# Four placement changes in a fused four-layer conditional kernel: a weight load, a bias chain, two products and two copies

## The chip, the cores and the metric

The kernel runs on one core of one Trainium2 chip. The metric is the device time of one execution in microseconds (us), over all engines of that core. TensorE multiplies matrices into PSUM, VectorE (DVE) and ScalarE (ACT) do the elementwise work, and SyncE (SP) and GpSimd (POOL) issue nearly all the DMAs that bring weights from DRAM.

## The reference

Four layers follow each other, and each adds its result to x (4 batches of 512 rows and 256 columns, float32). Condensed:

```python
x = x + L0(x, c)   # gated MLP of 1024: top-2 of 8 experts per batch, plus one shared MLP
x = x + L1(x, c)   # one expert per batch (argmax), hidden 512, with biases, silu(up) * gate
x = x + L2(x, c)   # x @ (sum_g c[b,g] * weight[g] * mask).T + bias
x = x + L3(x, c)   # x @ W_base.T + b_base + 2 * sum_e c[b,e] * (x @ As[e].T) @ Bs[e].T
```

`L0` is `gelu(x @ gate) * (x @ up) @ down` for each chosen expert, weighted. `L2` and `L3` are linear in x, so for each batch both, with their residual additions, come down to one 256x256 matrix and one row of biases.

## The kernel before

**Precision.** Every float32 product is made from three matmuls: each operand is split into a rounded high part (ScalarE, `ACT.Copy`) and the rest (VectorE, `subtract`), and TensorE adds high·high, high·low and low·high. So each new block of weights costs one ScalarE and one VectorE instruction of 128x768 before TensorE may use it (`split`, line 690 on ScalarE and line 1000 on VectorE).

**Order.** All five engines follow one order that is written out by hand, batch after batch. A batch has 16 or 18 *own* units `i` of 128 hidden columns. A unit is a gate-and-up product of 12 matmuls of 512 columns into `bank_a` and `bank_b`, the activation on ScalarE (line 703), the multiplication on VectorE (line 1011, or 1009 and 1013), the high part (711), the low part (1019), and a down product of 6 matmuls (lines 1702, 1703, 1706). TensorE does the down product of unit `i - 1` behind the gate-and-up product of unit `i`. Batches 0 and 2 end in *joint* units, in which the shared MLP of two batches is done together (`pair_unit`). `second()` is batch 1: at `i = 4` it also does the four chunks of layer 1 for batch 0 (`l1_chunks`, with `beside_first_l1` for what VectorE does beside them), at `i = 5` the sum `x2`, and from `i = 7` on VectorE gathers the matrix `a2` of the next batch in eleven steps.

**The folded matrix.** For each batch, `c_product` makes the layer 3 part, `a2` is the layer 2 part, and `ca_product` multiplies them; `CA_PLACE` says at which unit of batch 1 that stands. `x4` applies the result, and `output` adds the bias row and writes `out_sb`. `c_product(1)` in unit 11 waits for both halves of `output(1)` (`out_ready`), since it writes the same PSUM.

**The bias chain.** `bias_base`, `bias_lora` and `bias_columns` on VectorE make a column of biases per batch. POOL then writes it to DRAM with 4-byte elements (`bias_rows`, line 654), waits for that, and reads it back as rows for all partitions (`bias_all`, line 657). `output(1)` waits for that read (`bias_rows_in`) in VectorE's unit 10.

**SP's queue.** SP issues the pieces of layer 0's weights (two units each, 768 KB, in the order of `PIECE_ORDER`) into three slots, and between them the layer 1 weights: `first_l1(n)` loads one of `W_gate`, `W_down`, `W_up` (n = 0, 1, 2) in four DMAs of 128 KB, with elements of 128 bytes. All DMAs of SP go through one hardware queue and move their packets in the order of issue. Unit 12 of batch 0 is the first unit of piece `("own", 0, 12)`. In unit 10, ScalarE's order is `activate`, `split(0, 12)`, `hidden_hi(10)`.

**Copies of x.** Two ScalarE copies of 128x512 (`x0_copied`) keep batch 0's transposed x for the joint units.

Of the kernel before, what the change touches and what calls it, by code (L numbers as in the profile page):

```python
# [10 lines left out]
ACT = mybir.ActivationFunctionType  # L11
# [8 lines left out]
KD = D // P  # L20
# [44 lines left out]
SUMS_LO_AT = {0: 11, 2: 5}  # L65

C_PLACE = {0: 10, 1: 11, 2: 1, 3: 3}
CA_PLACE = {7: 0, 14: 1}
CA_LAST = 13
CA_HI_AT = {7: 0, 15: 1}  # L70
CA_LO_AT = {8: 0, 17: 1}
# [6 lines left out]
X2_SUM = {1: 5, 2: 5}  # L78
X2_PLACE = {1: 5, 2: 4}
XSUM_SECOND = 12  # L80
BIAS_BASE_IN = 5
X0_COPY_AT = 1
TURN_REST_LO_AT = {0: 2, 3: 3}
TURN_REST_AT = 1
L1_TURN = {13: 0, 14: 1, 15: 2, 16: 3}
# [104 lines left out]
def build(nc, t):  # L190
    ctx = ExitStack()
    with ctx:
# [108 lines left out]
        tail = ctx.enter_context(nc.psum_tensor("tail", [P, KD, S], F32))  # L301
# [168 lines left out]
        def _(sp):  # L470
# [73 lines left out]
            def first_l1(n):  # L544
                sp.wait_ge(*((l3_turn, 2), (l3_lo, 1))[n % 2])
                load_l1(sp.value_load(chosen[0:1, 2:3], min_val=0, max_val=E - 1), *l1_weights[n])
# [11 lines left out]
            for j, (kind, b, c) in enumerate(PIECE_ORDER):  # L558
                if j == 0:
                    continue  # L560
                own_skill = c - (SHARED if b < JOINT else 0)
                if kind == "own" and own_skill >= 0 and own_skill % MLP_CHUNKS == 0:
                    rows = skill_rows(b, own_skill // MLP_CHUNKS)
                load_piece(j, *(rows if kind == "own" and own_skill >= 0 else shared))
                if (kind, b, c) == ("own", 0, 4):
                    load_x(1)
                if (kind, b, c) == ("joint", 0, 2):
                    first_l1(0)
                if (kind, b, c) == ("joint", 0, 4):
                    first_l1(1)  # L570
                    first_l1(2)
                if (kind, b, c) == ("own", 1, 6):
                    sp.wait_ge(turn_f, 3 * C1)
                    load_x(2)
                    load_x(3)
                if (kind, b, c) in (("own", 1, 12), ("own", 2, 6), ("own", 3, 2)):
                    later_l1(b)
# [90 lines left out]
        def _(act):  # L668
# [36 lines left out]
            def hidden_hi(b, n):  # L705
                g = hiddens_before(b) + n
                act.wait_ge(hid_ready, g + 1)
                wait(act, down_done, same_tile_before(g) + 1)
                if g - 1 in JOINT_TO.values():
                    act.wait_ge(pair_down, 2 * units_before(b))  # L710
                nc.scalar.activation(hid_hi[:, tile_of(g)], hid[:, tile_of(g)], ACT.Copy).then_inc(hid_hi_ready, 1)  # L711
# [157 lines left out]
            def first_head():  # L869
                for i in range(UNIT_AT[0]):  # L870
                    activate(0, i, ACT.Gelu_apprx_tanh)
                    if i == 0:
                        hidden_hi(0, i)
                    if i + SPLIT_AHEAD <= UNIT_AT[0]:
                        split(0, i + SPLIT_AHEAD)
                    if i:
                        hidden_hi(0, i)
                    if 0 <= i - X0_COPY_AT < KD:
                        k = i - X0_COPY_AT
                        nc.scalar.activation(out_pair[:, k], tail[:, k, :], ACT.Copy).then_inc(x0_copied, 1)  # L880
                    if i == X1_HI_AT:
                        later_x_hi(1)
                    if i == L3_HI_AT:
                        l3_operand_hi()
                    if i in T_HI_AT:
                        combined_hi(0, T_HI_AT[i])
                    if i == MAIN_AT:
                        pair_main_hi(0, 0)
                    if i == SUMS_AT[0] + 1:
                        pair_sums_hi(0, 0)  # L890
                    if i == SUMS_LO_AT[0]:
                        weights_split_hi(c3_hi, c3[:, :], (weights_f, 1))
# [103 lines left out]
        def _(dve):  # L996
# [53 lines left out]
            def beside_first_l1(c):  # L1050

                for n_step in A_BESIDE_FIRST.get(c, ()):
                    a2_step_n(0, n_step)
                if c == 1:
                    x_turn_blocks(2)
                elif c == 2:
                    later_x_lo(2)
                    weights_split_lo(0, 2, a2_hi, a2_lo, a2[:, :])
                elif c == 3:
                    x_turn_blocks(3)  # L1060
                    bias_lora()
                    bias_columns()

            def stage_bias1(b):

# [318 lines left out]
            def second():  # L1384
                b = 1
                for i in range(OWN[b]):
                    n = hidden_of(b, i)
                    if i == 0:
                        pair_hidden_lo(0, UNITS[0] - 1, 0)
                        pair_hidden_lo(0, UNITS[0] - 1, 1)  # L1390
                    if i == SHARED:
                        dve.wait_ge(mine_staged, b + 1)
                    hidden(b, n, weight=mine[:, skill_of(b, i):skill_of(b, i) + 1] if i >= SHARED else None)
                    if i + SPLIT_AHEAD < OWN[b]:
                        split(b, i + SPLIT_AHEAD)
                    else:
                        split(JOINT, i + SPLIT_AHEAD - OWN[b])
                    hidden_lo(b, n)
                    if i == 0:
                        stage_mine(b)  # L1400
                        stage_bias1(b)
                        x_sum(0)
                    if i in TURN_REST_LO_AT:
                        turn_chunk_lo(0, TURN_REST_LO_AT[i])
                    if i == TURN_REST_AT:
                        turn_chunk(0, C1 - 1)
                    if i == X1_PLACE:
                        x1(b)
                    for step_n in A_FIRST.get(i, ()):
                        a2_step_n(0, step_n)  # L1410
                    if i == L1_PLACE[b]:
                        l1_chunks(b, n + 1)
                    if i == X2_SUM[b]:
                        x2(b, hidden_of(b, L1_PLACE[b]) + C1)
                        residual_lo(b, 1)
                    if i == X2_SUM[b] + 1:
                        later_x_lo(3)
                    if i in CA_LO_AT:
                        weights_split_lo(CA_LO_AT[i], 3, ca_hi, ca_lo, out0[:, 1, :])
                    if i == OUT_PLACE[b] + 1:  # L1420
                        output(b)
                    if i == C_PLACE[b]:
                        c3_sum(b)
                    if i == C_PLACE[b] + 1:
                        weights_split_lo(b, 1, c3_hi, c3_lo, c3[:, :])
                    if i == A_SECOND_SPLIT:
                        weights_split_lo(b, 2, a2_hi, a2_lo, a2[:, :])
                    for step_n in A_SECOND.get(i, ()):
                        a2_step_n(b, step_n)
                    if i == XSUM_SECOND:  # L1430
                        x_sum(b)
                    if i in L1_TURN_LO:
                        turn_chunk_lo(b, L1_TURN_LO[i])
                    if i in L1_TURN:
                        turn_chunk(b, L1_TURN[i])
# [69 lines left out]
            def pair_unit(b, m):  # L1505
# [26 lines left out]
                if m in PAIR_TURN[b]:  # L1532
                    turn_chunk(b, PAIR_TURN[b][m])
                hidden(b, n, weight=mine[:, 1:2])
                if unit == BIAS_BASE_IN:
                    bias_base()
                dve.wait_ge(pair_product, PRODUCTS * unit + 7)
                dve.wait_ge(pair_copy, COPIES * unit + 2)
                nc.vector.tensor_tensor(low_sum, bank_y[b][:, :], low_sum, ALU.add).then_inc(pair_sum, 1)
# [135 lines left out]
        def _(pe):  # L1675
# [234 lines left out]
            def second():  # L1910
                b = 1
                for i in range(OWN[b]):
                    if i == 1:
                        pe.wait_ge(pair_gelu, 2 * UNITS[0])
                        pe.wait_ge(pair_sum, 3 * UNITS[0])
                    l0_gate_up(b, i)
                    if i in CA_PLACE:
                        ca_product(CA_PLACE[i])
                    if i == 0:
                        l0_down(0, OWN[0] - 1)  # L1920
                    elif i == X2_PLACE[b]:
                        l1_down(b, C1 - 1, hidden_of(b, L1_PLACE[b]) + C1)
                    else:
                        if i == 1:
                            pair_down_of(0, UNITS[0] - 1, 0)
                            pair_down_of(0, UNITS[0] - 1, 1)
                        l0_down(b, i - 1)
                    if i == L1_PLACE[b]:
                        l1_chunks(b, i)
                    if i == OUT_PLACE[b]:  # L1930
                        x4(b)
                    if i == C_PLACE[b]:
                        c_product(b)
# [166 lines left out]
```

## Time and profile before

| what | value |
|---|---|
| time, median of 3 runs | 485.32 us (484.22 to 486.73) |
| the profiled execution's own time | 485.32 us |
| its span, first to last instruction | 483.7 us |
| TensorE busy | 477.0 us, 99% |
| VectorE busy | 396.3 us, 82% |
| ScalarE busy | 274.5 us, 57% |
| SP's DMA queue, share of the 16 DMA engines | 36.1% |

The profiled execution is the median one, and 1.6 us of its time lie outside the span. TensorE is never idle for long: a 512-column matmul starts every 0.23 us. The chain that ended last is nevertheless carried by SP's DMA issues for 9% of the span and by VectorE for 5%. Times of the rows are counted from the start of the span.

### The profile page before, as it was taken

The page shows a single profiled execution, that of the slowest core. Times are in us where ns is not written, and L with a number is a line of the kernel's source. Part 1 is how long each engine was busy: PE and PEld are TensorE (multiplying, and loading weights), DVE is VectorE, ACT ScalarE, POOL GpSimd, SP SyncE. Part 2 cuts the span into 40 slices and gives each one's busy share as a digit, 9 for nine tenths or more (in the row PEclk, how much of TensorE's full clock was granted, in tenths as well). Part 3 has the DMA queues.
Part 4 walks back from the last instruction along what each step waited for, and adds up shares of the span by engine and source line. Part 5 has one row for each costly group of instructions (what it writes and reads, how often), then busy time and mean ns, then how long its engine had stood idle before and what let it go on. Part 6 is the DMA issues. An engine that isn't in the chain of part 4 may idle for free.

```text
span 483.7 us, 6830 instructions
## 1 busy us (share of the span) xinstructions
PE 477.0 (99%) x2166; PEld 393.4 (81%) x2166; DVE 396.3 (82%) x699; ACT 274.5 (57%) x453; POOL 33.8 (7%) x56
## 2 busy tenths in 40 slices
PE   9999999999999999989999999999999999999997
PEld 7778877888888888778888888888888888888886
DVE  7679988887987898599988989888887799965455
ACT  5547586766555563356546556676765365544432
POOL 0913200000000010200000020000000100000000
PEclk9999999999999999999999999999999999999999
DMA  5979972403254048942481043404049323000002
GB/s 163 194 223 259 203 119 77 131 17 115 67 92 126 0 9 178 234 127 78 125 143 47 2 125 116 130 2 130 1 106 192 97 65 119 13 2 0 0 1 87
DMA packets 112908, 47.33 MB, mean 98 GB/s; under 512 B 66457, under 2 KB 111641, under 8 KB 112873
## 3 DMA queue, kind: packets, MB, share of 16 engines
q1 hardware_dynamic: 109728, 41.30, 36.1%
q0 software_dynamic: 2560, 5.21, 4.3%
q10 hardware_dynamic: 584, 0.39, 0.3%
q8 instruction: 17, 0.28, 0.2%
q14 instruction: 19, 0.15, 0.1%
HBM read 44.79 MB, written 2.10 MB: 97 GB/s over the span
## 4 chain that ended last, share of the span: by engine, by line
PE 81%; SPq 9%; DVE 5%; DMA 2%; issue 2%; ACT 1%; DVEq 0%; ACTq 0%
PE bank_a L1679 6%; PE bank_a L1678 6%; PE bank_a L1680 6%; PE bank_b L1679 6%; PE bank_b L1680 6%; PE bank_b L1678 6%; SPq L512 4%; PE out L1702 3%; PE out L1706 3%; PE out L1703 3%; PE tail L1703 3%; PE tail L1706 3%; PE tail L1702 3%; PE bank_a L1945 3%; PE bank_a L1946 3%; PE bank_a L1947 3%
## 5 line engine op out<-in xcount | busy, mean ns | idle before, releaser
L711 ACT ACTIVATE hid_hi<-hid 128x512 fp32r<-128x512 f32 x84 | 53.0, 631 | 81.5 <-DVE hid L1011 49.3
L1019 DVE TENSOR_TENSOR hid_lo<-hid,hid_hi 128x512 fp32r<-128x512 f32 x84 | 57.7, 687 | 17.5 <-ACT hid_hi L711 17.5
L1011 DVE SCALAR_TENSOR_TENSOR hid<-bank_b,mine,hid 128x512 f32<-128x512 f32 x64 | 47.5, 742 | 15.7 <-PE bank_b L1680 14.3
L703 ACT ACTIVATE hid<-bank_a 128x512 f32<-128x512 f32 x68 | 40.2, 591 | 31.3 <-PE bank_a L1680 30.4
L1000 DVE TENSOR_TENSOR res_lo<-raw,res_hi 128x768 fp32r<-128x768 f32 x36 | 34.3, 952 | 8.4 <-ACT res_hi L690 8.4
L690 ACT ACTIVATE res_hi<-raw 128x768 fp32r<-128x768 f32 x36 | 30.2, 840 | 10.8 <-DMA raw<-in_L_cond_skill_down 10.7
L1000 DVE TENSOR_TENSOR w_lo<-raw,w_hi 128x768 fp32r<-128x768 f32 x30 | 28.5, 950 | 3.2 <-ACT w_hi L690 3.2
L1678 PE MATMUL bank_a<-x_hi,res_hi 128*128 128x512 f32 x74 | 28.9, 390 | 0.0
L1679 PE MATMUL bank_a<-x_lo,res_hi 128*128 128x512 f32 x74 | 28.8, 390 | 0.0
L1678 PE MATMUL bank_b<-x_hi,res_hi 128*128 128x512 f32 x74 | 28.8, 389 | 0.0
L1680 PE MATMUL bank_b<-x_hi,res_lo 128*128 128x512 f32 x74 | 28.8, 389 | 0.0
L1680 PE MATMUL bank_a<-x_hi,res_lo 128*128 128x512 f32 x74 | 28.8, 389 | 0.0
L1679 PE MATMUL bank_b<-x_lo,res_hi 128*128 128x512 f32 x74 | 28.8, 389 | 0.0
L690 ACT ACTIVATE w_hi<-raw 128x768 fp32r<-128x768 f32 x30 | 25.1, 838 | 4.1 <-DMA raw<-in_L_cond_skill_down 4.1
L1679 PE MATMUL bank_a<-x_lo,w_hi 128*128 128x512 f32 x60 | 23.4, 390 | 0.0
L1678 PE MATMUL bank_a<-x_hi,w_hi 128*128 128x512 f32 x60 | 23.4, 390 | 0.0
L1680 PE MATMUL bank_b<-x_hi,w_lo 128*128 128x512 f32 x60 | 23.3, 389 | 0.0
L1680 PE MATMUL bank_a<-x_hi,w_lo 128*128 128x512 f32 x60 | 23.3, 389 | 0.0
L1678 PE MATMUL bank_b<-x_hi,w_hi 128*128 128x512 f32 x60 | 23.3, 389 | 0.0
L1679 PE MATMUL bank_b<-x_lo,w_hi 128*128 128x512 f32 x60 | 23.3, 389 | 0.0
L1945 PE MATMUL bank_a<-x_hi,w_hi 128*128 128x512 f32 x56 | 22.1, 395 | 0.1
L828 ACT ACTIVATE c<-bank_a 128x512 f32<-128x512 f32 x14 | 8.4, 598 | 23.7 <-PE bank_a L1947 23.7
(356 smaller groups left out, 1320.9 us busy)
## 6 DMA issues: line engine op xcount, KB each, us to landing
raw<-in_L_cond_skill_down SPq DMA_DIRECT2D x64, 128.0 KB, 3.4
raw<-in_L_cond_skill_gate SPq DMA_DIRECT2D x31, 256.0 KB, 3.1
raw<-in_L_cond_skill_up SPq DMA_DIRECT2D x31, 256.0 KB, 3.4
raw<-in_L_cond_shared_down SPq DMA_DIRECT2D x18, 128.0 KB, 3.7
raw<-in_L_cond_shared_gate SPq DMA_DIRECT2D x8, 256.0 KB, 3.5
raw<-in_L_cond_shared_up SPq DMA_DIRECT2D x8, 256.0 KB, 3.8
raw_gate<-in_L_cond_W_gate SPq DMA_DIRECT2D x16, 128.0 KB, 3.4
early<-in_L_cond_weight POOLq DMA_DIRECT2D x2, 1024.0 KB, 8.1
```

The costliest lines, as they stand in the source:

```text
L690: nc.scalar.activation(split_slots(b, i)[0], own_raw(b, i), ACT.Copy).then_inc(split_hi, 1)
L703: nc.scalar.activation(hid[:, tile_of(g)], bank_a[tile_of(g)][:, :], func, **kw).then_inc(act_ready, 1)
L711: nc.scalar.activation(hid_hi[:, tile_of(g)], hid[:, tile_of(g)], ACT.Copy).then_inc(hid_hi_ready, 1)
L1000: nc.vector.tensor_tensor(lo, own_raw(b, i), hi.bitcast(F32), ALU.subtract).then_inc(split_lo, 1)
L1011: ins = nc.vector.scalar_tensor_tensor(tile, bank, weight, tile, ALU.mult, ALU.mult)
L1019: nc.vector.tensor_tensor(hid_lo[:, tile], hid[:, tile], hid_hi[:, tile].bitcast(F32), ALU.subtract).then_inc(hid_lo_ready, 1)
L1678: nc.tensor.matmul(out, w_hi_, v_hi, start=start, stop=False)
L1679: nc.tensor.matmul(out, w_hi_, v_lo, start=False, stop=False)
L1680: return nc.tensor.matmul(out, w_lo_, v_hi, start=False, stop=stop)
L1702: nc.tensor.matmul(banks[:, j, :], hi[:, 4 + j], hid_hi[:, tile], start=start, stop=False)
L1703: nc.tensor.matmul(banks[:, j, :], lo[:, 4 + j], hid_hi[:, tile], start=False, stop=False)
L1945: nc.tensor.matmul(bank[:, :], w, v_hi, start=begin, stop=False, skip_group_check=not begin)
```

## The change

Four placements change, and no arithmetic does.

1. In SP's queue, `first_l1(2)` (the four `W_up` DMAs) moves from behind piece `("joint", 0, 4)` and `W_down` to directly behind `W_gate`, ahead of piece `("own", 0, 12)`.
2. `bias_base` leaves the last joint unit of batch 0 and stands where `bias_lora` and `bias_columns` stood, beside the fourth layer 1 chunk of batch 1; these two move to units 6 and 7 of batch 1.
3. `ca_product(0)` moves from behind the gate-and-up product of unit 7 to behind the down product that follows unit 6's. `ca_product(1)` stays in unit 14 but moves from ahead of that unit's down product to behind it.
4. Both copies of batch 0's x are made in unit 0, ahead of the splits of units 2 and 3, instead of one each at the ends of units 1 and 2.

```diff
-CA_PLACE = {7: 0, 14: 1}
+CA_PLACE = {6: 0, 14: 1}
...
-BIAS_BASE_IN = 5
-X0_COPY_AT = 1
+BIAS_LORA_AT = 6
+BIAS_AT = 7
...
                 if (kind, b, c) == ("joint", 0, 2):
                     first_l1(0)
+                    first_l1(2)
                 if (kind, b, c) == ("joint", 0, 4):
                     first_l1(1)
-                    first_l1(2)
...
                     if i == 0:
                         hidden_hi(0, i)
+                        for k in range(KD):
+                            nc.scalar.activation(out_pair[:, k], tail[:, k, :], ACT.Copy).then_inc(x0_copied, 1)
...
-                    if 0 <= i - X0_COPY_AT < KD:
-                        k = i - X0_COPY_AT
-                        nc.scalar.activation(out_pair[:, k], tail[:, k, :], ACT.Copy).then_inc(x0_copied, 1)
...
                     x_turn_blocks(3)
-                    bias_lora()
-                    bias_columns()
+                    bias_base()
...
+                    if i == BIAS_LORA_AT:
+                        bias_lora()
+                    if i == BIAS_AT:
+                        bias_columns()
...
-                if unit == BIAS_BASE_IN:
-                    bias_base()
...
                     l0_gate_up(b, i)
-                    if i in CA_PLACE:
-                        ca_product(CA_PLACE[i])
...
                     if i == L1_PLACE[b]:
                         l1_chunks(b, i)
+                    if i in CA_PLACE:
+                        ca_product(CA_PLACE[i])
```

On SP, between the layer 1 gate weights of batch 0 and the piece of unit 12 (`raw<-in_L_cond_skill_gate` is its first DMA), the difference of the two orders begins so; L546 reads the expert's number:

```order
 L512 DMA raw_gate<-in_L_cond_W_gate 32x32x32
+L546 TENSOR_LOAD chosen [waits l3_turn]
+L546 ISA x2
+L512 ISA
+L512 DMA raw_up<-in_L_cond_W_up 32x32x32
...
 L485 ISA [waits split_lo]
 L485 DMA raw<-in_L_cond_skill_gate 128x2x256
```

Four DMAs of `W_up`, 512 KB in all, now stand in the queue ahead of the piece.

On VectorE, in batch 1 from the fourth layer 1 chunk to unit 5, the order before was (L1227 turns batch 3's x, L1271 to L1279 are `bias_lora` and `bias_columns`):

```order
L1227 STREAM_TRANSPOSE out_sb<-raw_gate 128x1024 [waits x_in3]
L1271 TENSOR_TENSOR bias_all<-bias_all 128x256 [waits u3_in]
L1272 TENSOR_REDUCE bias_all<-bias_all 128x16 [waits prep_step]
L1277 TENSOR_TENSOR bias_all<-bias_all,picks 128x64 [waits prep_step]
L1278 TENSOR_REDUCE bias_cols<-bias_all 128x8 [waits prep_step]
L1279 SCALAR_TENSOR_TENSOR bias_cols<-bias_cols,base_b 128x8 [waits prep_step]
L1011 SCALAR_TENSOR_TENSOR hid<-bank_b,mine,hid 128x512 [waits b_ready,act_ready]
```

In the changed kernel, in the same batch from the end of unit 6 to the first step of `a2` in unit 7 (L1232 is the low part of batch 3's x, and all VectorE lines are one or two lower):

```order
L1232 TENSOR_TENSOR x_lo<-out_sb,x_hi 128x2x512 [waits x_hi_ready,x_turn]
L1269 TENSOR_TENSOR bias_all<-bias_all 128x256 [waits u3_in]
L1270 TENSOR_REDUCE bias_all<-bias_all 128x16 [waits prep_step]
L1010 SCALAR_TENSOR_TENSOR hid<-bank_b,mine,hid 128x512 [waits b_ready,act_ready,prep_step]
L999 TENSOR_TENSOR w_lo<-raw,w_hi 128x768 [waits split_hi]
L1018 TENSOR_TENSOR hid_lo<-hid,hid_hi 128x512 [waits hid_hi_ready]
L1275 TENSOR_TENSOR bias_all<-bias_all,picks 128x64
L1276 TENSOR_REDUCE bias_cols<-bias_all 128x8 [waits prep_step]
L1277 SCALAR_TENSOR_TENSOR bias_cols<-bias_cols,base_b 128x8 [waits prep_step]
L1077 TENSOR_SCALAR a<-early,picks 128x512 [waits tail_free,w2_in,a2_step]
```

The last instruction of the bias chain stood ahead of unit 5's multiplication and now stands behind unit 7's low part.

## Rows read from the trace of the kernel before

**Rows 1.** The page's first part: busy time, share of the span, instructions.

```profile
PE 477.0 (99%) x2166; PEld 393.4 (81%) x2166; DVE 396.3 (82%) x699; ACT 274.5 (57%) x453; POOL 33.8 (7%) x56
```

**Rows 2.** Waits of TensorE: in total, times, longest.

```profile
PE out L1678 <- DVE a_lo L1102: 1.5, 1, 1.5
...
PE tail L1702 <- ACT hid_hi L711: 0.8, 1, 0.8
```

**Rows 3.** Timeline of SP's queue, batch 0: start, duration, instruction.

```profile
36.96 3.38 SPq L512 DMA_DIRECT2D raw_gate<-in_L_cond_W_gate  x4
41.77 2.75 SPq L485 DMA_DIRECT2D raw<-in_L_cond_skill_gate  x1
...
60.44 7.82 SPq L512 DMA_DIRECT2D raw_up<-in_L_cond_W_up  x4
```

**Rows 4.** Stretches: length, busy PE, PEld, DVE, ACT, POOL, clock, DMA share, GB/s.

```profile
38.00:41.00 3.00, 3.00 (x14) 2.48 (x14) 2.54 (x9) 2.92 (x6) 2.30 (x3) 1.00 0.94 157
41.00:47.00 6.00, 6.00 (x28) 4.97 (x27) 6.00 (x11) 5.75 (x12) 1.69 (x3) 1.00 0.99 331
...
49.00:52.00 3.00, 3.00 (x18) 2.59 (x17) 2.90 (x7) 1.69 (x4) 2.12 (x3) 1.00 1.15 305
```

**Rows 5.** Timeline of ScalarE in units 10 and 11 of batch 0.

```profile
52.30 0.85 ACT L690 ACTIVATE res_hi<-raw 128x768 fp32r<-128x768 f32 x1 [1.61 <-DMA raw<-in_L_cond_skill_down]
53.21 0.63 ACT L711 ACTIVATE hid_hi<-hid 128x512 fp32r<-128x512 f32 x1
...
56.97 0.63 ACT L711 ACTIVATE hid_hi<-hid 128x512 fp32r<-128x512 f32 x1 [2.12 <-DVE hid L1011]
```

**Rows 6.** Timeline of TensorE: down products of units 10 and 11.

```profile
55.13 0.39 PE L1702 MATMUL out<-hid_hi,w_hi 128*128 128x512 f32 x1
...
57.86 0.40 PE L1702 MATMUL out<-hid_hi,w_hi 128*128 128x512 f32 x1
```

**Rows 7.** Timeline of VectorE: the two halves of the bias work, in their old places.

```profile
122.68 0.41 DVE L1261 CUSTOM_DVE_ANT_0 bias_all<-base_nat,bias_all 128x256 f32<-128x256 f32 x1
...
123.99 0.69 DVE L1539 TENSOR_TENSOR xs<-bank_b,xs 128x512 f32<-128x512 f32 x1
...
167.53 0.38 DVE L1271 TENSOR_TENSOR bias_all<-bias_all 128x256 f32<-128x256 f32 x1
...
168.40 0.23 DVE L1277 TENSOR_TENSOR bias_all<-bias_all,picks 128x64 f32<-128x64 f32 x1
...
169.00 0.74 DVE L1011 SCALAR_TENSOR_TENSOR hid<-bank_b,mine,hid 128x512 f32<-128x512 f32 x1
```

**Rows 8.** Timeline of POOL: the bias write and the read behind it.

```profile
169.37 1.52 POOL L654 DMA_DIRECT2D bias_rows<-bias_cols  x2 [105.58 <-DVE bias_cols L1279]
181.15 0.56 POOL L657 DMA_DIRECT2D bias_all<-bias_rows  x1 [10.26 <-DMA bias_rows<-bias_cols]
```

**Rows 9.** DMA issues between 165 and 205 us: count, size, median to landing.

```profile
bias_all<-bias_rows POOLq DMA_DIRECT2D x1, 512.0 KB, 8.6
...
out_x<-out_sb POOLq DMA_DIRECT2D x1, 512.0 KB, 4.7
bias_rows<-bias_cols POOLq DMA_DIRECT2D x2, 2.0 KB, 10.1
bias_raw<-in_L_cond_b_up POOLq DMA_DIRECT2D x1, 2.0 KB, 4.3
```

**Rows 10.** Stretch behind the bias write, columns as in rows 4.

```profile
173.00:176.00 3.00, 3.00 (x20) 2.69 (x19) 2.26 (x4) 2.92 (x6) 0.00 (x0) 1.00 0.22 13
```

**Rows 11.** Timeline of VectorE in batch 1: `x2`, first step of `a2`, unit 10, `output(1)`.

```profile
171.13 1.40 DVE L1131 SCALAR_TENSOR_TENSOR xs<-out,bias,xs 128x512 f32<-128x512 f32 x2
...
180.14 0.48 DVE L1079 TENSOR_SCALAR a<-early,picks 128x512 f32<-128x512 f32 x1
...
191.71 0.75 DVE L1011 SCALAR_TENSOR_TENSOR hid<-bank_b,mine,hid 128x512 f32<-128x512 f32 x1 [1.76 <-PE bank_b L1680]
...
193.85 1.28 DVE L1138 TENSOR_TENSOR out_sb<-out,bias_all 128x512 f32<-128x512 f32 x2
```

**Rows 12.** Timeline of TensorE: gate-and-up of unit 7, `c_product(1)`.

```profile
172.05 0.39 PE L1678 MATMUL bank_a<-x_hi,w_hi 128*128 128x512 f32 x1
...
196.88 0.28 PE L1678 MATMUL out<-b_y_hi,a_hi 128*128 128x256 f32 x1
```

**Rows 13.** Timeline of ScalarE, batch 1: the split of unit 14.

```profile
203.95 0.84 ACT L690 ACTIVATE res_hi<-raw 128x768 fp32r<-128x768 f32 x1 [4.17 <-DMA raw<-in_L_cond_skill_down]
```

## The prediction, made before the changed kernel ran

> **What bounds the kernel now.** I read the page's busy times first: TensorE is busy for 477.0 of 483.7 us [rows 1]. Nothing that is merely hidden work can pay; a placement pays only if it takes a stall of TensorE away, and costs only if it makes one. So the second view is TensorE's waits. Away from the first ten and last ten microseconds, there are two that matter, 0.8 us for a high part and 1.5 us for `a_lo`, together 2.3 us [rows 2]. Both lie near 205 and 210 us in batch 1. The reader should see how little there is to win: 2.3 us of 485, 0.5%, about what a measurement of this kernel can tell from no change. The third view is the timeline backwards from these waits. ScalarE stood 4.17 us until the piece of unit 14 had landed [rows 13]. That piece was late because SP's loads had hardly moved since POOL's write of the bias columns: 13 GB/s behind it, with one core's whole traffic queued [rows 10]. The question for each edit is then what it does to TensorE's slack at the two places where DMA is late already.
>
> **Edit 1, W_up ahead of the piece of unit 12.** Before, this piece starts to be issued at 41.77 and its first DMA takes 2.75 us to issue, so the queue is full [rows 3]. The DMA engines are busy for 0.94 to 1.15 of every stretch from 38 to 52 us [rows 4]; there is no idle time in which another 512 KB could go. With the 128-byte elements of layer 1 weights the queue moves 157 GB/s (the first line of [rows 4]), so W_up in front costs the piece 0.512 MB / 157 GB/s, or 3.3 us. Three other loads of POOL, which came behind the piece, now fall beside it; I add 1.1 us for them (256 KB and more at the 305 GB/s of the last line), 4.4 us in all, with bounds of 3.3 and 7 (the long W_up issue of 7.82 us at 60.44 shows how slow the queue can be after 55 us [rows 3]). ScalarE already waits 1.61 us for that piece, until 52.30 [rows 5]. Queued behind this wait on ScalarE is the high part of unit 10 (53.21, done at 53.84), for which TensorE comes at 55.13: a slack of 1.3 us. The high part of unit 11 is done at 57.60, TensorE comes at 57.86: a slack of 0.26 us [rows 5, 6]. So of 4.4 us about 4.1 reach TensorE. What W_up gains by coming 20 us earlier is hidden: it is first read in batch 0's joint units, after 76 us. The loads behind its old place come earlier, which I put at nothing, since TensorE shows no wait there. **Term: +4.1 us, bounds +3 and +6.7.**
>
> **Edit 2, the bias chain.** In the joint unit 1.31 us go (122.68 to 123.99), and there TensorE had no wait: nothing is won. Beside the layer 1 chunk 1.47 us (167.53 to 169.00) give way to the same 1.31, so unit 5 starts 0.16 us earlier. In unit 6 `bias_lora` adds 0.87 (167.53 to 168.40), in unit 7 `bias_columns` adds 0.60 (168.40 to 169.00) [rows 7]. VectorE's first `a2` step, at 180.14, follows these directly [rows 11], so with -0.16 + 0.87 + 0.60 the columns are ready at about 181.4, 12.4 us later than at 169.0. VectorE has that back by unit 10, where it stood 1.76 us idle. But POOL's DMAs go with them. Before, from the columns to the issue of the read took 181.15 - 169.00 = 12.1 us [rows 7, 8], and the read 8.6 [rows 9]: landed at 189.8, four microseconds ahead of `output(1)` at 193.85 [rows 11]. Now the read is issued at 181.4 + 12.1 = 193.5. For its time the bounds are 4.7 us (the store of the same 512 KB) and 8.6 (its own) [rows 9]; I take 7, nearer its own, since it will again meet the loads that the write held back. It lands at 200.5, `output(1)` ends 1.3 us later at 201.8, and `c_product(1)`, for which TensorE came at 196.88 [rows 12], waits until then. Behind VectorE's wait are queued an `a2` step and the multiplication of unit 11, for which TensorE comes later than for `c_product`. **TensorE loses 4.9 us here, bounds 2.6 and 6.5.** The piece of unit 14 is then no longer late: SP can issue layer 1's weights before the write, and TensorE and ScalarE come later.
>
> On the write: rows show 10.1 us from issue to landing for 2 KB of 4-byte elements [rows 9]. The Trainium skill, "DMA: Bandwidth & Descriptors", section on the anatomy of one DMA, gives about 2.0 us fixed plus the bytes over 436 GB/s. By that figure, as an estimate, write and read would take about 2 and 3 us, and the chain would be in time. The trace disagrees with it for this DMA.
>
> **Edit 3, the products.** `ca_product(1)` behind the down product comes 6 matmuls of 0.227 us later, 1.4 us, which alone would take the 1.5 us wait of rows 2 away but for 0.1. With edit 2 the work after TensorE's long wait has caught up too, so both waits, 2.3 us, go. **Term: -2.3 us.** `ca_product(0)` now stands at 172.05, right behind unit 5's down product [rows 12], and needs `x2`, done at 172.53 [rows 11]; with -0.16 it waits 0.3 to 0.5 us. As edit 2's wait ends at a time that DMA sets, this is swallowed: nothing.
>
> **Edit 4, the copies.** Two ScalarE copies of some 0.5 us each stand ahead of unit 2's split and may hold TensorE by up to 0.8 us near 13 us; a DMA sets ScalarE's time again a few microseconds later, so I take 0, bounds -0.3 and +0.5.
>
> **Sum.** 485.3 (the profiled execution, which is also the median) + 4.1 + 4.9 - 2.3 = 492.0 us. With all low bounds 488.3, with all high ones 496.7.
>
> **The rivals.**
> (a) *The bias chain comes in time.* If the write lands as the small loads of POOL do (4.3 us) and the read as the store (4.7) [rows 9], it is there by about 192 and VectorE never waits. For it: both rows are from the same stretch. Against: the only write of this kind took 10.1. Then only edit 1 costs: 485.3 + 4.1 - 2.3 = 487.1, range 486 to 489.
> (b) *The piece of unit 12 comes in time*, because W_up drains beside POOL's big load. For it: 331 GB/s flow from 41 to 47 us. Against: the DMA engines' share is 0.99 then [rows 4], so that nothing is left. Then 485.3 + 4.9 - 2.3 = 487.9, range 485.5 to 489.5.
> (c) *Faster.* Both (a) and (b): the one mechanism is that DMA queues hold nobody, and edit 3's 2.3 us stand alone: 483.0, with the 0.3 of edit 4 482.7. It decides where W_up delays the piece by less than the 0.26 us of slack and the read lands before 194.
> (d) *TensorE's clock falls.* Two waits of over 3 us are new to this kernel, whose granted clock is 1.00 in all stretches shown. At the lower of its two levels a matmul takes twice its time; if each wait is followed by some 3 us of work at that level, 1.5 us are lost for each: 495. The Trainium skill, "TensorE: Matmul & The Clock Gate", section on why this matters for your kernels, warns that idle gaps between bursts put the array back to the lower clock; the two present waits are too short to show it.
> (e) *Nothing happens*: the two new stalls are each under 1 us and balance what goes, 485.3.
>
> **How the numbers follow.** Forecast 0.52; (a) 0.13; (b) 0.11; (c) 0.09; (d) 0.09; (e) 0.06. The time is the forecast's, 492.0; its own range is 488.3 to 496.7. The overall range runs from 485.0, which leaves out (c), to 497.0, which takes in (d). Faster by over 0.5% means under 482.9 and slower over 487.7. Of (c) two thirds are faster, 0.06; the same are the rest of (c), (e), most of (a) and half of (b), 0.22; slower 0.72.
>
> **What would show it.** In the changed kernel: ScalarE's wait for the piece of unit 12 in unit 10 grows from 1.6 to about 6 us, and TensorE shows waits of about 3 and 1 us for high parts between 55 and 62 us. VectorE waits some 6 us for `bias_all` before `output(1)`, and TensorE some 5 us for the second half of it before `c_product(1)`. The waits of rows 2 are gone, and the piece of unit 14 no longer holds ScalarE. The prediction is wrong if the piece of unit 12 lands less than 1 us later than before, or if the write of the bias columns lands in under 5 us.

## The result, and the profile after

The changed kernel took 504.31 us (median of 4 runs, 503.10 to 504.75) against 484.77 (483.55 to 486.73) for the kernel before beside it: ratio 1.0395, 95% interval 1.0354 to 1.0436. Its profiled execution took 500.07 us, span 498.4; it is the shortest of this kernel's executions. The forecast was 492.0 with a range to 497.0: the sign is right, the size is not. 19.5 us were lost where 6.7 were expected.

The page's first part and its clock row, which answer to [rows 1]:

```profile
PE 479.7 (96%) x2166; PEld 397.2 (80%) x2166; DVE 396.5 (80%) x699; ACT 275.1 (55%) x453; POOL 33.7 (7%) x56
...
PEclk9999969999999999989999999999999999999999
```

There are as many instructions as before, and the busy times agree within 4 us. So most of the 15 us between the two profiled executions is idle time of TensorE; its own busy time grew by 2.7 us. The clock row has two dips, near 65 us and near 215 us.

Waits of TensorE (total, times, longest), beside [rows 2]:

```profile
PE out L1702 <- ACT hid_hi L711: 9.8, 1, 9.8
PE out L1678 <- DVE out_sb L1136: 3.8, 1, 3.8
...
PE bank_a L1678 <- DVE w_lo L999: 0.4, 1, 0.4
PE out L1678 <- DVE xs L1129: 0.3, 1, 0.3
```

The two waits of [rows 2] that edit 3 was to remove are gone. In their place stand one of 9.8 us, one of 3.8, and two small ones that edits 4 and 3 make (`only_4` and `only_3` below show each alone).

**The first wait.** SP's queue (start, duration), beside [rows 3]:

```profile
38.68 11.51 SPq L512 DMA_DIRECT2D raw_up<-in_L_cond_W_up  x4
50.37 1.53 SPq L485 DMA_DIRECT2D raw<-in_L_cond_skill_gate  x1
...
52.60 1.38 SPq L488 DMA_DIRECT2D raw<-in_L_cond_skill_down  x2
```

SP is busy issuing W_up for 11.5 us, where the sum allowed 3.3, and the piece of unit 12 is issued from 50.37 on. Between 50 and 54 us these were issued (count, KB each, median us to landing):

```profile
raw<-in_L_cond_skill_gate SPq DMA_DIRECT2D x1, 256.0 KB, 7.3
raw<-in_L_cond_skill_up SPq DMA_DIRECT2D x1, 256.0 KB, 9.7
raw<-in_L_cond_skill_down SPq DMA_DIRECT2D x2, 128.0 KB, 9.8
...
u_row<-u POOLq DMA_DIRECT2D x1, 0.5 KB, 10.8
```

The piece now needs nearly 10 us from issue to landing, and POOL's write of `u`, half a kilobyte issued in the middle of it, needs 10.8. ScalarE (beside [rows 5]) takes up the piece at 63.10:

```profile
63.10 0.84 ACT L690 ACTIVATE res_hi<-raw 128x768 fp32r<-128x768 f32 x1 [13.94 <-DMA raw<-in_L_cond_skill_down]
63.84 0.61 ACT L711 ACTIVATE hid_hi<-hid 128x512 fp32r<-128x512 f32 x1
```

Stretches (columns as in [rows 4]):

```profile
58.00:62.00 4.00, 0.00 (x0) 0.00 (x0) 0.00 (x0) 0.00 (x0) 0.07 (x1) 0.74 0.90 85
62.00:66.00 4.00, 1.49 (x4) 1.21 (x5) 2.03 (x3) 2.36 (x4) 0.47 (x1) 0.50 0.97 192
66.00:70.00 4.00, 4.00 (x11) 3.17 (x10) 3.31 (x7) 1.63 (x3) 0.00 (x0) 0.50 0.57 89
```

From 58 to 62 us nothing computes, the DMA engines are 0.90 busy and move 85 GB/s. Then TensorE works at a granted clock of 0.50, its lower level of 1.2 GHz: 11 matmuls in the last 4 us, where 0.227 us each gives 17.

**The second wait.** POOL in batch 1, beside [rows 8]:

```profile
193.30 1.51 POOL L654 DMA_DIRECT2D bias_rows<-bias_cols  x2 [130.83 <-DVE bias_cols L1277]
205.21 0.55 POOL L657 DMA_DIRECT2D bias_all<-bias_rows  x1 [10.40 <-DMA bias_rows<-bias_cols]
```

VectorE, beside the last line of [rows 11]:

```profile
211.63 1.29 DVE L1136 TENSOR_TENSOR out_sb<-out,bias_all 128x512 f32<-128x512 f32 x2 [5.56 <-DMA bias_all<-bias_rows]
```

TensorE, beside [rows 12]:

```profile
212.97 0.39 PE L1678 MATMUL out<-b_y_hi,a_hi 128*128 128x256 f32 x1 [3.79 <-DVE out_sb L1136]
```

This is the chain as forecast. From the write to the read's issue it takes 11.9 us (11.8 in the kernel before, 181.15 - 169.37 [rows 8]; the sum's 12.1 counts from 169.00), and the read 6.4 (7 in the sum). VectorE waits 5.56 us (6) and TensorE 3.8 (4.9).

Added over all of TensorE's rows, the time between starts beyond what the matmuls take at full rate is about 14 us before and 29 after. Of the difference some 12 lie between 50 and 76 us: about 10 are the wait and 2.7 the half-rate matmuls, less some small gaps that the kernel before had there. Some 2.8 lie between 190 and 220: 3.8 are the wait, 1.4 to 1.6 the half-rate matmuls, less the 2.3 of the old waits of [rows 2].

### The profile page after: what moved, and what is told of

It is laid out like the page before. It is cut to its first block, busy times and chain, and to the rows that moved or that the text cites. A ratio compares the mean times of both kernels' runs of the same rounds, so it can differ in the third digit from the quotient of the medians.

```text
span 498.4 us, 6830 instructions
## 1 busy us (share of the span) xinstructions
PE 479.7 (96%) x2166; PEld 397.2 (80%) x2166; DVE 396.5 (80%) x699; ACT 275.1 (55%) x453; POOL 33.7 (7%) x56
## 4 chain that ended last, share of the span: by engine, by line
PE 76%; DMA 7%; SPq 7%; DVE 6%; issue 2%; ACT 1%; POOL 0%; ACTq 0%; DVEq 0%
PE bank_a L1678 6%; PE bank_a L1680 6%; PE bank_a L1679 6%; PE bank_b L1678 6%; PE bank_b L1680 6%; PE bank_b L1679 6%; PE tail L1702 3%; PE tail L1703 3%; PE tail L1706 3%; DMA raw<-in_L_cond_skill_down 3%; SPq L512 3%; PE out L1702 3%; PE bank_a L1945 3%; PE out L1706 3%; PE out L1703 3%; PE bank_a L1946 3%
## 5 line engine op out<-in xcount | busy, mean ns | idle before, releaser
L1702 PE MATMUL out<-hid_hi,w_hi 128*128 128x512 f32 x36 | 14.8, 412 | 9.8 <-ACT hid_hi L711 9.8
## 6 DMA issues: line engine op xcount, KB each, us to landing
early<-in_L_cond_weight POOLq DMA_DIRECT2D x2, 1024.0 KB, 10.2
```

The costliest lines, as they stand in the source:

```text
L1702: nc.tensor.matmul(banks[:, j, :], hi[:, 4 + j], hid_hi[:, tile], start=start, stop=False)
```

## The experiments

### Each edit alone, and the change without edit 1

Edit 1 undone in the changed kernel (`undo_1`), and edit 1 alone in the kernel before (`only_1`):

```diff
                 if (kind, b, c) == ("joint", 0, 2):
                     first_l1(0)
-                    first_l1(2)
                 if (kind, b, c) == ("joint", 0, 4):
                     first_l1(1)
+                    first_l1(2)
```

> The changed kernel with edit 1 undone (W_up again behind piece (joint, 0, 4) and W_down). Theory: of the 19.5 us, nearly all but the bias chain's wait is edit 1's: TensorE's wait of 9.8 us at 54 us and the matmuls at the lower clock behind it go. What is left is edit 2's wait of about 4 us before c_product(1), some 1.5 us of matmuls at the lower clock behind it, minus the 2.3 us of waits that are gone: 487 to 489 us. Rival, that edits 2 to 4 cost as much again because VectorE and ScalarE lose their lead: 492 us or more.

Measured: 492.40 us, ratio 1.0134 (1.0089 to 1.0180). Taking one edit back returns 12 us, but more stays than the theory said. The time is the rival's, but its cause is not: no wait for a lost lead of VectorE or ScalarE came up (those that edits 4 and 3 make are 0.4 and 0.3 us). It is the wait before `c_product(1)` that is 7.3 us, twice what it was with edit 1. TensorE's wait and VectorE's row:

```profile
PE out L1678 <- DVE out_sb L1136: 7.3, 1, 7.3
...
202.24 1.29 DVE L1136 TENSOR_TENSOR out_sb<-out,bias_all 128x512 f32<-128x512 f32 x2 [9.08 <-DMA bias_all<-bias_rows]
```

> The kernel before with edit 1 alone. Theory: ScalarE waits about 14 us for the piece of unit 12, TensorE about 10 us, and some 3 to 5 us go to matmuls at the lower clock behind that: 498 to 501 us. Rival, that the 10 us come about only together with edits 2 and 4: under 492 us, which is what my own sum for edit 1 (4.1 us) would give: 489.

Measured: 499.48 us, ratio 1.0288 (1.0258 to 1.0319), as expected. In the profiled execution, the longest of them with 502.57 us, TensorE's longest wait is 12.5 us, one of three of its kind, and the old 1.5 us for `a_lo` is still there:

```profile
PE out L1702 <- ACT hid_hi L711: 13.7, 3, 12.5
...
PE out L1678 <- DVE a_lo L1102: 1.5, 1, 1.5
```

Edit 2 alone (`only_2`: `bias_base` beside the chunk of layer 1, the other two steps in units 6 and 7):

```diff
-                    bias_lora()
-                    bias_columns()
+                    bias_base()
...
+                    if i == BIAS_LORA_AT:
+                        bias_lora()
+                    if i == BIAS_AT:
+                        bias_columns()
...
-                if unit == BIAS_BASE_IN:
-                    bias_base()
```

> The kernel before with edit 2 alone (the bias chain 12 us later). Theory: VectorE waits 5 to 6 us for bias_all, TensorE about 4 us before c_product(1), the waits of 0.8 and 1.5 us before are gone, and some matmuls run at the lower clock: 487 to 489 us. Rival, that edit 3 is what took the 1.5 us wait away: it stays here, 489 to 490.5 us.

Measured: 491.33 us, ratio 1.0133 (1.0111 to 1.0155), above the ranges of theory and rival. The missed part is the length of the write. POOL's timeline:

```profile
180.35 1.52 POOL L655 DMA_DIRECT2D bias_rows<-bias_cols  x2 [118.34 <-DVE bias_cols L1279]
194.86 0.55 POOL L658 DMA_DIRECT2D bias_all<-bias_rows  x1 [12.98 <-DMA bias_rows<-bias_cols]
```

A stretch between the two, columns as in [rows 4]:

```profile
183.00:191.00 8.00, 7.66 (x45) 6.61 (x45) 6.85 (x11) 3.58 (x6) 0.00 (x0) 1.00 0.95 22
```

The write takes 14.5 us up to the read's issue, and for 8 us of it the DMA engines are 0.95 busy while 22 GB/s flow. The read lands at 201.5, where VectorE has stood 8.4 us, and TensorE waits 6.6 where about 4 was expected. The wait for `a_lo` is gone without edit 3, so either edit removes it.

Edit 3 alone:

```diff
-CA_PLACE = {7: 0, 14: 1}
+CA_PLACE = {6: 0, 14: 1}
...
-                    if i in CA_PLACE:
-                        ca_product(CA_PLACE[i])
...
+                    if i in CA_PLACE:
+                        ca_product(CA_PLACE[i])
                     if i == OUT_PLACE[b]:
                         x4(b)
```

> The kernel before with edit 3 alone (ca_product(0) and (1) each behind the down product). Theory: ca_product(1) no longer waits 1.5 us for a_lo, ca_product(0) waits 0.3 to 0.5 us, the 0.8 us wait stays: 484.0 to 484.6, which is within the error of no change. Rival: edit 3 moves the 1.5 us wait to the next thing that TensorE waits for, since the late piece of unit 14 and not the order is behind it: 485.0 to 485.5, with a new wait of about 1 us near 210.

Measured: 483.49 us, ratio 0.9975 (0.9952 to 0.9998). TensorE's waits are as the theory had them: 1.5 us gone and 0.4 new, which makes the 1.1 us by which the median fell. The interval only just leaves out no change. Edit 3 is the one part that gains by itself:

```profile
PE tail L1702 <- ACT hid_hi L711: 0.8, 1, 0.8
PE out L1678 <- DVE xs L1131: 0.4, 1, 0.4
```

Edit 4 alone:

```diff
                     if i == 0:
                         hidden_hi(0, i)
+                        for k in range(KD):
+                            nc.scalar.activation(out_pair[:, k], tail[:, k, :], ACT.Copy).then_inc(x0_copied, 1)
...
-                    if 0 <= i - X0_COPY_AT < KD:
-                        k = i - X0_COPY_AT
-                        nc.scalar.activation(out_pair[:, k], tail[:, k, :], ACT.Copy).then_inc(x0_copied, 1)
```

> Edit 4 alone (the two copies of batch 0's first x behind the first high part, both in unit 0). Theory: TensorE waits some 0.4 us near 13 us for w_lo, and it stays lost, as nothing that a DMA sets comes behind: 485.0 to 485.6, not to be told from no change. Rival: the copies in unit 0 take room from ScalarE later and win up to 0.3 us: 484.7.

Measured: 485.16 us against 485.26, ratio 0.9998 (0.9975 to 1.0021). The 0.4 us wait for `w_lo` is there in the trace; its cost is too small to be told from no change.

The four edits alone move the median by +14.5, +6.4, -1.1 and -0.1 us against the kernel before in their own comparison: +19.7, and all together +19.5. That the sum fits doesn't show that they are independent: in `undo_1` edits 2 to 4 together cost 7.5 us where their single costs add up to 5.2, and edit 1 on top of them 12 where alone it costs 14.5. With `undo_1`'s interval of 2.2 us to either side this can be chance or two interactions that cancel.

### What makes edit 1 dear

The write of `u` held back until unit 12 is split, first together with edit 1, then alone as the control:

```diff
             pool.wait_ge(u3_done, 1)
+            pool.wait_ge(split_lo, splits_done(0, 12))
             pool.dma_start(u3_dram.rearrange("a p -> p a"), u3[:, :], allow_slow_non_contiguous=True).then_inc(u3_out, 16)
```

> Edit 1 alone, and POOL's small write of u (128 elements of 4 bytes, line 649) waits until the split of unit 12 is done, so that it can't fall beside the loads of that piece. Theory A: that write holds SP's queue back (100 to 200 packets per us between 55 and 62 us, against over 1000 before it); without it the piece comes about 4 us late instead of 11, TensorE waits 3 to 5 us: 488 to 491 us. Theory B: it is W_up's 128-byte packets and the full queue alone: no change against edit 1 alone, 498 to 501 us.

> The kernel before with POOL's small write of u (and all that POOL issues behind it) held back until VectorE has split unit 12; nothing else. It is the control for edit 1 with the late write (493.9 us). Theory: the late write is free, since its row is first needed behind 120 us: 485.0 +-0.7, so that the 8.9 us of that kernel are W_up's own. Rival: the late write meets the loads of the joint pieces or W_up at its old place and holds them for 10 us: 487 or more, and part of the 8.9 us is the write's at its new place.

Measured: with edit 1 493.91 us, ratio 1.0190 (1.0155 to 1.0225); alone 484.92, ratio 1.0012 (0.9982 to 1.0042). The median shows no cost of the late write by itself, within 2 us, though a single execution took up to 489.28. The control is not an exact one: its write starts at 55.97 us, while with edit 1 it starts at 61.81, since unit 12 is split later there. With edit 1 the late write saves 5.6 of 14.5 us. Neither theory holds for all of it: 8.9 us remain, a wait of 6.4 us and the half-rate matmuls behind it. TensorE, then SP's queue, in the kernel with edit 1 and the late write:

```profile
PE out L1703 <- ACT hid_hi L712: 6.4, 1, 6.4
...
40.09 10.20 SPq L512 DMA_DIRECT2D raw_up<-in_L_cond_W_up  x4
50.47 1.09 SPq L485 DMA_DIRECT2D raw<-in_L_cond_skill_gate  x1
```

ScalarE takes up the piece at 59.41, 3.7 us sooner than in the changed kernel. Its row, and a stretch of the same kernel:

```profile
59.41 0.84 ACT L691 ACTIVATE res_hi<-raw 128x768 fp32r<-128x768 f32 x1 [9.53 <-DMA raw<-in_L_cond_skill_down]
...
55.00:61.00 6.00, 0.18 (x1) 0.18 (x2) 0.72 (x1) 1.59 (x3) 0.00 (x0) 0.64 0.97 256
```

In the same stretch the changed kernel, with the write in flight, moved half of that:

```profile
55.00:61.00 6.00, 0.00 (x0) 0.00 (x0) 0.00 (x0) 0.00 (x0) 0.00 (x0) 0.91 1.24 128
```

But W_up still holds the queue for 10.2 us. What runs beside it is POOL's load of layer 2's weights, 2 MB issued at 38 us, while in the kernel before the first reader comes at 136 us:

```profile
37.80 1.79 POOL L624 DMA_DIRECT2D early<-in_L_cond_weight  x2 [11.33 <-DVE res_lo L1001]
```

The next run moves it:

```diff
-            for k in range(KD):
-                pool.dma_start(w2_raw[:, :, k * D:(k + 1) * D],
-                               t["L2_cond_weight"][:, k * P:(k + 1) * P, :].rearrange("g p d -> p g d")).then_inc(w2_in, 16)
...
             pool.dma_start(bias_all[:, 3, 0:P], u3_dram.broadcast_to([P, P])).then_inc(u3_in, 16)
+            for k in range(KD):
+                pool.dma_start(w2_raw[:, :, k * D:(k + 1) * D],
+                               t["L2_cond_weight"][:, k * P:(k + 1) * P, :].rearrange("g p d -> p g d")).then_inc(w2_in, 16)
```

> Edit 1 with the late write of u (493.9 us, TensorE 6.5 us idle in unit 10), and POOL's 2 MB load of layer 2's weights (issued at 38 us, first read at 136 us) moved behind the read of u, near 66 us. Theory A: W_up took 10 us of SP's queue, and not the 3.3 us of my sum, because POOL's 2 MB flow beside it; without them W_gate and W_up drain in about 5 us, the piece of unit 12 lands 0 to 3 us later than in the kernel before, and the time is 485 to 487. Rival: the 128-byte elements of W_up are slow by themselves; then the piece comes as late as before, and the time stays at 492 to 495.

Measured: 484.36 us, ratio 0.9999 (0.9970 to 1.0027). Within 1.5 us, edit 1 costs nothing any more. The kernel before with the 2 MB moved and without edit 1 was not run. But that kernel has no wait of TensorE in [rows 2] near 50 us that the move could take away, so a gain of the move itself is unlikely to hide a cost of edit 1. SP's queue:

```profile
39.78 3.55 SPq L512 DMA_DIRECT2D raw_up<-in_L_cond_W_up  x4
```

ScalarE, at the split that waited until 63.10 in the changed kernel:

```profile
50.48 0.85 ACT L691 ACTIVATE res_hi<-raw 128x768 fp32r<-128x768 f32 x1 [1.14 <-DMA raw<-in_L_cond_skill_down]
```

W_up is issued in 3.55 us without the 2 MB beside it, close to the 3.3 of the sum, and in 10.2 with them; its DMAs land in 3.4 and 8.5 us (medians). Between 40 and 50 us of the kernel with edit 1 and the late write, where the 2 MB still ran beside W_up, the queues shared the engines like this (packets, MB, share of 16 engines; q0 is POOL's, q1 SP's):

```profile
q0 software_dynamic: 636, 2.09, 63.4%
q1 hardware_dynamic: 3336, 0.42, 39.5%
```

SP's packets are 128 bytes each, POOL's over 3 KB. The Trainium skill, "DMA: Bandwidth & Descriptors", section on queues, rings and completion order, says that a DMA engine takes packets from its queues in turn. In the trace both queues move at once, and SP's, with its small packets, got 42 GB/s of it. It is not one packet of each in turn, as the trace counts them: SP's queue moved 3336 to POOL's 636, five for one. So the rows show that the two share the engines and that small packets get few bytes; that taking turns is the reason is argued, and no run separates it from another limit.

### What makes edit 2 dear

Edit 2 alone without the two writes of the bias columns and without the wait for them; the read takes other rows, so that the output carries a wrong bias:

```diff
-            for k in range(KD):
-                pool.dma_start(bias_dram[:, k * P:(k + 1) * P].rearrange("b p -> p b"), bias_cols[:, k],
-                               allow_slow_non_contiguous=True).then_inc(bias_rows_out, 16)
-            pool.wait_ge(bias_rows_out, 32)
...
-                           bias_dram.rearrange("(a b) d -> a (b d)", a=1).broadcast_to([P, B * D])).then_inc(bias_rows_in, 16)
+                           t["L3_cond_W_base"][0:B, :].rearrange("(a b) d -> a (b d)", a=1).broadcast_to([P, B * D])).then_inc(bias_rows_in, 16)
```

> Edit 2 alone (491.3 us), without POOL's two writes of the bias columns and without the wait for them: the 512 KB read takes other rows of DRAM (of L3's W_base) and is issued as soon as the columns are there; the output therefore carries a wrong bias. Theory: the write is 12 of the 21 us between the columns and output(1); without it the read is issued near 181 us and lands by 190, output(1) and c_product(1) wait for nothing, the clock stays, SP's loads are not held, and the time is 482.5 to 483.5. Rival: the read is slow beside layer 1's weights whoever comes before it, and c_product(1) still waits 2 us or more: 486 or more.

Measured: 482.82 us, ratio 0.9946 (0.9921 to 0.9971): 8.5 us less than edit 2 alone, and 2.4 less than the kernel before. The read is issued at 182.74, and VectorE adds the bias at 195.43 without a wait (its row names none):

```profile
195.43 1.28 DVE L1134 TENSOR_TENSOR out_sb<-out,bias_all 128x512 f32<-128x512 f32 x2
```

A stretch behind the read's issue:

```profile
185.00:190.00 5.00, 4.64 (x31) 3.80 (x30) 4.96 (x8) 2.48 (x4) 0.00 (x0) 1.00 0.93 218
```

With as busy DMA engines (0.93) 218 GB/s flow where 22 flowed with the write; 0.29 of these 1.09 MB are POOL's read, 0.79 are SP's loads. So 2 KB of writes are the chain's cost and hold back the loads too. Of the old waits of [rows 2] the 1.5 us one is gone here; for high parts two of 0.4 us are left.

### What the clock costs

Edit 2 alone, with 27 matmuls whose result nobody reads in front of `c_product(1)`:

```diff
                     if i == C_PLACE[b]:
+                        wait_pair_free(1, 11+1)
+                        for _ in range(27):
+                            nc.tensor.matmul(bank_a[tile_of(hiddens_before(1) + 11+1)][:, :], xs_hi[:, 0, 0:P], xs_hi[:, 0, 0:S], start=True, stop=True)
                         c_product(b)
```

> The kernel before with edit 2 alone (491.3 us, TensorE 6.6 us idle before c_product(1), and some 14 matmuls behind it at half the clock), and with 27 further matmuls of 512 columns in front of c_product(1), whose result nobody reads: 27 x 0.227 = 6.1 us of work in place of most of the idle time. Theory A: the clock falls because TensorE stands still, and it costs about 2 us on top of the wait. Then the wait shrinks to about 0.5 us, the matmuls behind it run at 0.227 us, and the time falls to about 489.2 (488.5 to 490). Rival: the slow matmuls have another cause (the same loads that hold the bias read, say); then they stay slow and the time stays at 491.3.

The first matmul of `c_product(1)`, the first behind it and the first of the next down product; without the filling:

```profile
202.84 0.58 PE L1680 MATMUL out<-b_y_hi,a_hi 128*128 128x256 f32 x1 [6.61 <-DVE out_sb L1138]
...
204.29 0.63 PE L1680 MATMUL bank_a<-x_hi,w_hi 128*128 128x512 f32 x1
...
208.65 0.39 PE L1704 MATMUL tail<-hid_hi,res_hi 128*128 128x512 f32 x1
```

and with it:

```profile
195.92 6.28 PE L1937 MATMUL bank_a<-xs_hi 128*128 128x512 f32 x27
202.04 0.28 PE L1680 MATMUL out<-b_y_hi,a_hi 128*128 128x256 f32 x1
...
205.50 0.39 PE L1704 MATMUL tail<-hid_hi,res_hi 128*128 128x512 f32 x1
```

The same 18 matmuls take 5.81 us (202.84 to 208.65) behind the idle engine and 3.46 (202.04 to 205.50) behind the busy one: 2.35 us are the clock's. A further 0.8 us between these two executions are not: in the one with the filling the bias landed at 199.93 and not at 201.50, so that `c_product(1)` could start as soon as the filling was done. Measured as a whole: 488.94 us against 491.33, ratios 1.0113 (1.0076 to 1.0150) and 1.0133 (1.0111 to 1.0155). The medians agree with the rows, but the intervals overlap, so this reading rests on the rows and not on the times.

### A version that beats both

If the waits of [rows 2] come from the write's place, an earlier place takes them away. Behind joint unit 5 of batch 0 the queues are nearly empty: from 127 to 136 us of the kernel before the DMA engines are 0.01 busy and move 2 GB/s.

```diff
-                    bias_lora()
-                    bias_columns()
...
-                if unit == BIAS_BASE_IN:
+                if unit == BIAS_BASE_IN - 1:
                     bias_base()
+                if unit == BIAS_BASE_IN:
+                    bias_lora()
+                    bias_columns()
```

> The earlier bias chain without edit 3 (with edit 3: 482.3 us). Theory: the chain's place alone takes both waits away (0.8 and 1.5 us), and edit 3 adds nothing: 482.3 to 483.0. Rival: the 1.5 us wait for a_lo belongs to the order of products and stays: 483.7 to 484.3.

> The kernel before with the bias chain earlier, in place of later: bias_base in joint unit 4 and bias_lora and bias_columns in joint unit 5 of batch 0, so that the columns are written some 45 us sooner, and edit 3. Theory: the two waits of the kernel before, 0.8 and 1.5 us, come from the write in front of the loads of unit 14's piece; away from there the time is 482.7 to 483.3, both waits gone. Rival: the slow write stops the loads at its new place just as it did at the old, and some other piece is late: a new wait of 1 us or more between 125 and 160 us, and 484.5 or more.

Measured: 482.35 us, ratio 0.9936 (0.9914 to 0.9958); with edit 3 as well 482.27, ratio 0.9952 (0.9923 to 0.9982). No gain of edit 3 shows once the write is away. The write is nearly as slow in a quiet queue, 8.7 us of waiting against 10.3, but it meets nobody:

```profile
123.89 1.52 POOL L654 DMA_DIRECT2D bias_rows<-bias_cols  x2 [61.18 <-DVE bias_cols L1277]
134.12 0.55 POOL L657 DMA_DIRECT2D bias_all<-bias_rows  x1 [8.71 <-DMA bias_rows<-bias_cols]
```

Of TensorE's waits only the 1.2 us in the first two microseconds, which every version has, are left in this kernel.

## Why the prediction was wrong, by its own steps

- **What bounds the kernel**: held in the main. Time was won and lost at stalls of TensorE and in the half-rate matmuls behind them; both large stalls came at the two places named.
- **Edit 1, +4.1 us (bounds 3 and 6.7): the term that failed.** Measured +14.5. Of the 12.8 us by which the whole forecast fell short, by the single runs about 10.4 are this term's, 1.5 edit 2's and 1.2 edit 3's. The path is the one described (the piece of unit 12, ScalarE's split, the high part of unit 10, TensorE), but the piece came 10.8 us later than before (63.10 against 52.30), not 4.4. There was one wait on it and not the two forecast: the high part of unit 11 was ready at 68.40, and TensorE came for it at 69.80. Two parts of the sizing fell. First, 0.512 MB / 157 GB/s took the rate of a stretch in which SP's queue had the engines nearly to itself and used it for one in which POOL's 2 MB ran: 3.55 us without them, 10.2 beside them. The 331 GB/s in the second line of [rows 4] were nearly all POOL's: of the 1.99 MB in that stretch 1.91 went through its queue and 0.08 through SP's. The prediction itself called the engines full from 38 to 52 us (its 1.15 was not even the highest share, from 47 to 49 us it was 1.28), but it added no time for sharing them. Second, the "three other loads" for which 1.1 us was added had a small write behind them, that of `u`. It had always followed the piece, so TensorE had never waited for it; edit 1 put the piece into it. Holding it back saves 5.6 us. Its price stood in POOL's timeline of the kernel before, in two rows that the sum left out:

```profile
52.93 0.56 POOL L649 DMA_DIRECT2D u_row<-u  x1
63.25 0.54 POOL L651 DMA_DIRECT2D bias_all<-u_row  x1 [9.76 <-DMA u_row<-u]
```

- **Edit 2, +4.9 us (2.6 to 6.5)**: the chain is right link by link. In the changed kernel the wait is 3.8 us, by itself 6.6 and without edit 1 7.3, the last two above the upper bound. The write took 11.9, 14.5 and 14.0 us up to the read's issue, where the kernel before gave 11.8. The clock adds 1.4 to 2.4, which the term left out, so that this edit's whole cost alone is 6.4.
- **Edit 3, -2.3 us**: both waits went, but edit 2 alone removes the 1.5 us one as well and brings the other down to 0.3. Alone edit 3 gains 1.1 us and leaves the 0.8 us wait, and `ca_product(0)` waits the 0.4 us forecast.
- **Edit 4, 0**: held; the wait near 13 us came out at 0.4 us.
- **Rival (d), the clock**: its mechanism is real, but it was set up wrongly. It was given 0.09 as an alternative to the forecast, while it follows from the forecast's own waits. It was sized at 1.5 us a wait, by 3 us of slow work that no row gave. It measured 2.7 behind the first and 1.4 behind the second wait, and 2.35 where the filling took it away. Added to the forecast, the measured 2.7 and 1.4 would have given 496.1, inside the range and still too little. The Trainium skill, "TensorE: Matmul & The Clock Gate", section on why this matters for your kernels, warns of idle gaps between bursts; this case's rows agree, with a granted clock of 0.50 behind the 9.8 us wait.
- **Rivals (a), (b), (c), (e)** did not come. `late_u_w2` shows that (b) would have come without POOL's 2 MB beside W_up and with the late write, and `only_2_nowrite` that (a) would have come without the write.

**Still open.** The profiled execution of the changed kernel is 4.2 us shorter than its median. A wait before `c_product(1)` of 7 in place of 3.8 us, as in undo_1, would fit, but no profile of a longer run shows it. Nor was the move of the 2 MB tried without the late write of `u`, so how the 14.5 us divide between them is known in one order only. Why a small write takes so long, and by what it holds the loads back, no run shows.

## What to carry to other kernels

Divide bytes by a queue's rate only with what the other queues have in flight in that very stretch: read the two queues' packets apart, not the GB/s of both. When a load is moved later, list every DMA that it will now meet, small writes first, and look up in the trace what each of them did to the others. Each new stall of several microseconds on TensorE is costed with its tail of half-rate matmuls, in the forecast itself.

## What the runs showed of the hardware

A write of 0.5 or 2 KB in 4-byte pieces took 7.9 to 13.0 us of waiting after its issue over all runs, and 8.4 and 8.7 where hardly anything else moved. In 8 us of edit 2's write 22 GB/s moved, while the 16 DMA engines counted as 0.95 busy; without it 218 GB/s moved at 0.93. The share alone does not give such a stretch away: behind the same write in the kernel before it was 0.22, with 13 GB/s [rows 10]. A queue of 128-byte packets needed 3.55 us to issue 0.512 MB, and 10.2 us beside a queue of large packets. TensorE's granted clock stood at 1.00 when a wait of 6.6 us was filled with matmuls. Behind unfilled waits of 3.8, 6.4 and 9.8 us some 7, 13 and 12 matmuls ran at half rate.
